# Transposed tiles of a gated adjacency matrix, taken by pairs of block rows

**Trace summary.** How to read it: one execution, slowest core, us unless ns; L and a number is a source line. 1 busy time by engine, 2 the same in 40 slices (tenths; PEclk the granted TensorE clock), 3 DMA queues, 4 the chain that set the end, 5 groups by cost and what they waited for, 6 DMA issues and landing times.

```text
span 184.7 us, 3043 instructions; the slowest of 8 cores (183.0 to 184.7 us)
## 1 busy us (share of the span) xinstructions
PE 154.3 (84%) x844; PEld 70.5 (38%) x848; DVE 101.9 (55%) x385; ACT 53.8 (29%) x137; POOL 45.6 (25%) x47
## 2 busy tenths in 40 slices
PE   0281477689979999999999999999999999999910
PEld 0150123245534565265333433433343435466610
DVE  2857788988648984272730075443045376017682
ACT  0655334556875998111100111000100110011000
POOL 2056014356443523403220012040004003002401
PEclk9997557999999999999999999999999999999995
DMA  5999999999999735999970000000000000000020
GB/s 71 264 320 317 339 323 332 323 312 307 323 327 292 206 43 150 308 293 337 317 297 20 0 0 0 4 0 0 0 0 0 4 2 0 0 4 0 0 85 28
DMA packets 12064, 27.46 MB, mean 149 GB/s; under 512 B 1808, under 2 KB 5136, under 8 KB 12048
## 3 DMA queue, kind: packets, MB, share of 16 engines
q1 hardware_dynamic: 12048, 27.27, 47.6%
HBM read 26.74 MB, written 0.52 MB: 148 GB/s over the span
## 4 chain that ended last, share of the span: by engine, by line
PE 65%; SPq 19%; DMA 8%; DVE 3%; issue 2%; POOLq 1%; ACT 0%; DVEq 0%; ACTq 0%
PE acc L405 41%; SPq L296 11%; DMA k_upper<-upper 8%; SPq L294 8%; PE acc L366 7%; PE turned L351 4%; PE gates L405 4%; PE turned L387 4%; PE acc L369 3%; PE gates L340 1%; PE turned L385 1%; POOLq L122 1%; DVE gates L643 0%; DVE k_upper L600 0%; DVE degree_h L624 0%
## 5 line engine op out<-in xcount | busy, mean ns | idle before, releaser
L405 PE MATMUL acc<-adjacency,k_upper 128*64 128x512 f32 (+1 forms) x384 | 77.2, 558 | 0.0
L405 PEld LDWEIGHTS acc<-adjacency,k_upper 128*64 128x64 f32 x384 | 27.9, 137 | 45.0 <-issue 42.6
L568 POOL TENSOR_TENSOR rstd<-variance,minus_half 128x8 f32<-128x8 f32 (+1 forms) x7 | 12.1, 1730 | 75.4 <-DVE variance L636 71.2
L696 DVE SCALAR_TENSOR_TENSOR k_upper<-turned,k_upper 128x64 f32<-128x64 f32 x48 | 7.5, 220 | 35.6 <-PE turned L387 35.5
L590 DVE TENSOR_TENSOR k_upper<-k_upper,adjacency 128x512 f32<-128x512 f32 (+3 forms) x29 | 20.6, 709 | 9.4 <-DMA k_upper<-upper 9.4
L475 ACT ACTIVATE gates<-gates 128x512 f32<-128x512 f32 (+3 forms) x40 | 20.7, 525 | 16.4 <-PE gates L340 12.4
L600 DVE SCALAR_TENSOR_TENSOR k_upper<-k_upper,gates 128x512 f32<-128x512 f32 (+3 forms) x40 | 23.6, 600 | 1.5 <-ACT gates L475 1.1
L340 PE MATMUL gates<-u_right,u_left 128*128 128x512 bf16 (+3 forms) x36 | 13.5, 386 | 11.7 <-DVE k_upper L600 11.2
L369 PE MATMUL acc<-k_upper,degree_h 128*64 128x512 f32 (+3 forms) x80 | 23.2, 585 | 0.0
L542 POOL TENSOR_TENSOR k_upper<-k_upper,adjacency 128x512 f32<-128x512 f32 x11 | 16.5, 1502 | 20.3 <-DMA k_upper<-upper 20.3
L488 ACT ACTIVATE product_out<-acc 128x512 f32<-128x512 f32 (+1 forms) x8 | 4.5, 568 | 56.0 <-PE acc L405 50.1
(11 more groups left out here) (65 smaller groups left out, 119.6 us busy)
## 6 DMA issues: line engine op xcount, KB each, us to landing
adjacency<-upper SPq DMA_DIRECT2D x10, 512.0 KB, 13.1
k_upper<-upper SPq DMA_DIRECT2D x10, 512.0 KB, 15.6
adjacency<-lower SPq DMA_DIRECT2D x8, 512.0 KB, 14.2
adjacency<-upper SPq DMA_DIRECT2D x2, 448.0 KB, 12.6
k_upper<-upper SPq DMA_DIRECT2D x2, 448.0 KB, 14.7
adjacency<-lower SPq DMA_DIRECT2D x2, 448.0 KB, 11.2
adjacency<-upper SPq DMA_DIRECT2D x2, 384.0 KB, 14.8
k_upper<-upper SPq DMA_DIRECT2D x2, 384.0 KB, 16.5
```

What stands on the lines that cost most here:

```text
L405: m = nc.tensor.matmul(acc_of(n)[a * C:(a + 1) * C, :], h[l][:, j * C:(j + 1) * C], Wt[:, j, c * CH + k0 * P:c * CH + k1 * P], start=(j == ...
```

**Starting point.**

- time, median of 3 runs: 185.49 us (185.0 to 185.9)
- the profiled execution: its time: 186.26 us
- its span (slowest core; all cores 183.0 to 184.7): 184.7 us
- TensorE busy: 154.3 us, 84%
- VectorE busy: 101.9 us, 55%
- ScalarE busy: 53.8 us, 29%
- GpSimd busy: 45.6 us, 25%
- HBM read: 26.74 MB

**Computes.**

```python
A = sigmoid(U @ U.T)
K = 0.5 * (adj + adj.T) * A            # symmetric
d = rsqrt(max(K.sum(-1), 1e-12))
h = relu(layernorm(x))
x = x + w_scale * (d[:, None] * K * d[None, :]) @ h
h = relu(layernorm(x))
for l in range(3):
    h = relu(layernorm(adj.T @ (h @ W[l]) + b[l] + h) * gamma[l] + beta[l])
x = x + h
```

**Change tried.** Before, a flip is one destination row n and one chunk of four source rows: up to four transposes into one PSUM bank and one copy of up to 512 columns. A full flip waits until all four source rows of the chunk are past, and one is placed in each slot from then on. After, a turn is two source rows (m, m + 1) and a pair of destination rows (n, n + 1): four transposes into one bank and two copies of 256 columns, one to each destination row (for the tile next to the diagonal, one transpose and one copy of 128). A turn is placed in the first slot after its last unit, at most two in a slot. The columns of row sums grow from 8 to 12 for each block row, and scratch data that lies in the lower part of `adjacency` at the start is moved next to the diagonal.

```diff
-    FLIPS_AT = [[] for _ in UNITS]
-    for n in range(T):
-        if n % TC:
-            FLIPS_AT[FIRST[n]].append((n, n // TC))
-    for b in range(1, NC):
-        slots = list(range(FIRST[TC * b], LAST[TC * b + TC - 1] + 1))
-        full = [(n, b - 1) for n in range(TC * b, T)]
-        for s, f in zip(slots, full):
-            FLIPS_AT[s].append(f)
+    TURN_NEEDS = []
+    for m in range(0, T, 2):
+        TURN_NEEDS.append((UNITS.index((m, (m + 1) // TC)), [(m + 1, m, 1)]))
+        for c in range((m + 1) // TC, NC):
+            to = range(max(m + 2, TC * c), TC * (c + 1))
+            for n in to[::2]:
+                TURN_NEEDS.append((UNITS.index((m + 1, c)), [(n, m, 2), (n + 1, m, 2)]))
+    TURNS_AT = [[] for _ in range(NU + 1)]
+    waiting = sorted(TURN_NEEDS, key=lambda turn: (turn[0], turn[1][0][0]))
+    for u in range(NU + 1):
+        for k in range(2):
+            if waiting and waiting[0][0] < u and (k == 0 or len(waiting) > 3 or LAST[waiting[0][1][0][0]] < u + 2):
+                TURNS_AT[u].append(waiting.pop(0)[1])
...
-        rows = sb("row_sums", [P, T, 2 * NC])
+        rows = sb("row_sums", [P, T, NC + HT])
...
+        def early(row, w, last=0):
+            end = row * P - last
+            return Wt[:, row, end - w:end]
...
-            def flip(f):
-                n, c = FLIPS[f]
-                at = flip_tiles(n, c)
-                pe.wait_ge(k_made, UNITS.index((at[-1], n // TC)) + 1)
+            def turn(f):
+                pe.wait_ge(k_made, turn_unit(f) + 1)
                 if f >= TURNED:
                     pe.wait_ge(flip_out, f - TURNED + 1)
-                for k, m in enumerate(at):
-                    t = nc.tensor.transpose(turned[:, f % TURNED, k * P:(k + 1) * P],
-                                            Kt[:, tile_at(m, n):tile_at(m, n) + P], ident[:, :])
+                at = 0
+                for n, first, k in TURNS[f]:
+                    for m in range(first, first + k):
+                        t = nc.tensor.transpose(turned[:, f % TURNED, at:at + P],
+                                                Kt[:, tile_at(m, n):tile_at(m, n) + P], ident[:, :])
+                        at += P
                 t.then_inc(flip_in, 1)
...
-            def flip_to_sbuf(f):
-                n, c = FLIPS[f]
-                cols = len(flip_tiles(n, c)) * P
+            def turn_to_sbuf(f):
                 act.wait_ge(flip_in, f + 1)
-                nc.scalar.activation(Wt[:, n, c * CH:c * CH + cols], turned[:, f % TURNED, 0:cols], ACT.Copy,
-                                     accum_out=rows[:, n, NC + c:NC + c + 1]).then_inc(flip_out, 1)
+                at = 0
+                for n, first, k in TURNS[f]:
+                    copy = nc.scalar.activation(Wt[:, n, first * P:(first + k) * P], turned[:, f % TURNED, at:at + k * P],
+                                                ACT.Copy, accum_out=rows[:, n, NC + first // 2:NC + first // 2 + 1])
+                    at += k * P
+                copy.then_inc(flip_out, 1)
```

More of the change, by code:

```diff
@@ L82, in unit_at, with turns_before, turns_needed, turn_unit @@
         return tile_at(m, first_tile(m, c))
-    def flip_tiles(n, c):
-        return range(TC * c, min(TC * (c + 1), n))
-    FLIPS_AT = [[] for _ in UNITS]
-    for n in range(T):
-        if n % TC:
-            FLIPS_AT[FIRST[n]].append((n, n // TC))
-    for b in range(1, NC):
-        slots = list(range(FIRST[TC * b], LAST[TC * b + TC - 1] + 1))
-        full = [(n, b - 1) for n in range(TC * b, T)]
-        for s, f in zip(slots, full):
-            FLIPS_AT[s].append(f)
[L97 to L104, removed]
+    TURN_NEEDS = []
[11 more added lines that the diff above has]
+                TURNS_AT[u].append(waiting.pop(0)[1])
+    TURNS = [turn for at in TURNS_AT for turn in at]
+    def turns_before(u):
+        return sum(len(at) for at in TURNS_AT[:u])
+    def turns_needed(n):
+        return 1 + max((f for f, turn in enumerate(TURNS) if n in [to for to, _, _ in turn]), default=-1)
+    def turn_unit(f):
+        return max(UNITS.index((m + k - 1, n // TC)) for n, m, k in TURNS[f])
     AIDED = [u for u, (m, c) in enumerate(UNITS) if u < 2 or (u % 3 == 2 and unit_cols(m, c) == CH and u < 34)]
@@ L157, in adjacency_mixer @@
         mean_all, var_all, rstd_all = (a.rearrange("p a t -> p (a t)") for a in (mean[:, :, :], var[:, :, :], rstd[:, :, :]))
[L160 to L164, removed]
+        def early(row, w, last=0):
+            end = row * P - last
+            return Wt[:, row, end - w:end]
+        UW = T * R
+        u_in = early(T - 3, UW).rearrange("p (t r) -> p t r", t=T)
+        u_rest = [early(T - 3, UW, (1 + m) * UW).rearrange("p (t r) -> p t r", t=T) for m in range(2)]
+        u_part = early(T - 3, 3 * UW // 2, 3 * UW).bitcast(bf16).rearrange("p (t m r) -> p t m r", t=T, m=3)
+        x_square = early(T - 4, T * C)
+        cat = [early(T - 1 - side, T * P // 2).bitcast(bf16).rearrange("p (t k) -> p t k", t=T) for side in range(2)]
         def freed(k):
@@ L454, in _ @@
                     gate(u + AHEAD)
-                turns = list(range(flips_before(u), flips_before(u + 1))) if u < NU else []
+                turns = list(range(turns_before(u), turns_before(u + 1))) if u < NU else []
                 shares = [(s, p) for s, halves in CONTRACT_AT[u] for p in halves]
@@ L463, in _ @@
                     if i < len(turns):
-                        flip(turns[i])
+                        turn(turns[i])
             pe.wait_ge(const_in, 16 * 6)
@@ L509, in _ @@
                     gate(u + AHEAD)
-                for f in range(flips_before(u), flips_before(u + 1)):
+                for f in range(turns_before(u), turns_before(u + 1)):
                     if f == 0:
                         act.wait_ge(x_var_made, 1)
-                    flip_to_sbuf(f)
+                    turn_to_sbuf(f)
             def first_square(q):
@@ L606, in sum_degree @@
                 dve.wait_ge(k_made, LAST[n] + 1)
-                if flips_needed(n):
-                    dve.wait_ge(flip_out, flips_needed(n))
+                if turns_needed(n):
+                    dve.wait_ge(flip_out, turns_needed(n))
                 nc.vector.tensor_reduce(deg[:, n:n + 1], rows[:, n, :], AX.X, ALU.add).then_inc(deg_summed, 1)
```

**Outcome.** Run time went down by 0.91%.

| | before | after |
|---|---|---|
| time, median of 19 runs | 185.49 us | 184.0 us |
| ratio, 95% interval | | 0.9909 (0.989 to 0.9928) |
| the profiled execution: its time | 186.26 us | 183.33 us |
| its span | 184.7 us | 181.8 us |
| ScalarE busy | 53.8 us | 58.1 us |

The change makes the kernel 0.91% faster by the ratio, 1.7 us of 185.49, with the interval clear of 1 (the two medians lie 1.5 us apart).

A forecast was written before the change was run, and what follows sets the result against it. The adjacency stream paces the stage until 53.7 us, TensorE from 56.6 us. 3.5 us for 24 fewer transposes, less 1.1 us for VectorE and loads, saves 2.4 us: 183.1 us, range 181.4 to 186.2.

The forecast's parts named there:

- The main cause: Build stage of the gated matrix, slots 28 to 39: TensorE work left there counts; transposes fall from 60 to 36.
- The first term of the sum: TensorE in slots 28 to 39: 24 fewer transposes at 0.147 us each take 3.5 us off the tail.
- The loss term: Tail and first layer: busy VectorE and late loads of the matrix's lower half take 1.1 us off the saving.
- no price to pay: ScalarE: 64 copies for 36 cost some 4 us, mostly before slot 28; from there it has less to do.
- The way to a slower kernel: Slots 5 to 8: 28 slow transposes delay gates, VectorE can't catch up; 2 us lag beyond the saving, 187 us.
- The clock: TensorE in slots 5 to 8: granted clock is 0.58, so each transpose takes about twice as long.

**Why the prediction was right in direction and the gain smaller.**

The forecast was 2.4 us faster, 183.1 us, from this sum: 24 transposes of 0.147 us leave the stretch in which TensorE is the pace (3.5 us), ScalarE's extra copies cost nothing there, and 1.1 us is lost to VectorE and to the loads of the lower half. Measured were 184.0 us and a ratio of 0.9909 (0.989 to 0.9928), 1.7 us faster.

**The main cause was named rightly.** The gain is the TensorE work taken out of the last 12 slots of the build stage, 60 tile transposes before and 36 after, and moved to where the stream of loads leaves TensorE idle. Two runs show it. With the new pair turns placed so late that 60 transposes stood there again, the kernel took 187.05 us, 0.65% above the kernel before. With everything as changed, but 24 transposes done twice in those slots, it took 185.63 us, the kernel before to 0.1%. The time from slot 28 to the first layer fell from 28.5 to 26.1 us with the change, and the three layers behind it take the same 77.2 us of multiplies and wait for nothing.

**The first term of the sum was too large.** A transpose in that stretch was priced at 0.147 us, a quarter of the 0.59 us that four of them took. The chain of waits of the kernel before also holds a row with four in 0.44 us:

```profile
57.72 0.59 PE turned L351 x4
...
59.64 0.44 PE turned L351 x4
```

From start to start a transpose takes 0.11 us when another follows; the rest of the 0.59 us belongs to the first (0.165 us) and the last (0.2 us) of a turn that stands between two contractions. Leaving 24 of them out saved 2.4 us of TensorE's time (7.4 us for the 60 of that stretch, 5.0 us for the 36 that are left, medians of the 8 cores), not 3.5. Doing 24 a second time added 2.2 us.

**The loss term was not found at work.** It was put at 1.1 us, for VectorE and for the loads. The stretch got shorter by 2.4 us, all that the transposes gave up, and TensorE's idle time in it is 0.3 us before and after.
- VectorE: with its additions cut to 16 columns in the last ten units the stretch got 0.2 us shorter, and VectorE only waited longer for ScalarE's sigmoids (2.3 us for 0.7).
- The lower half of the matrix: the first layer starts 2.6 us earlier (median of the cores) and its multiplies still never wait for a load.

So the forecast of 2.4 us for this stretch came true by luck: two errors of 1.1 us, a price too high and a loss that wasn't there, cancelled.

**The difference to the time is open.** 0.7 us lies between the 2.4 us of that stretch and the 1.7 us of the times. All kernels with the early turns show 0.4 to 0.7 us of it, those with late turns and the kernel before about none, so some 0.6 us seems to be lost outside the typical core's stretch: ahead of slot 28, or on single cores. With one copy per turn, for one, a single core's stretch was 27.1 us for 26.0, with 1.1 us of waits for VectorE's products. This is worked out from differences between a median time and one profiled execution each, and no run isolates it; spreading the bursts didn't bring it back.

**ScalarE.** That it has less to do in the tail, and so no price to pay, held: from slot 28 to the first layer it is busy for 14.26 us after and 16.11 us before, on the slowest cores, and one copy per turn instead of two changed nothing (0.9902 for 0.9909). The forecast had no word on how close ScalarE was before: with the old placement, splitting the wide copies alone cost 1.0 us (186.93 us, 0.56%). From copy to copy ScalarE takes 0.58 us for 512 columns and 0.36 us for 256, so a split adds 0.14 us. The Trainium skill, "ScalarE: Activation LUTs", section "Rules for kernel authors", gives about 0.83 ns per element beside a fixed part; the trace agrees, with 0.60 us for 512 columns and 0.38 us for 256 (0.22 us for 256 more, 0.86 ns each). The Trainium skill, "Perfetto Trace Analysis", section "Optimizing Scalar/DVE Operations", says that grouping into larger operations can help if the engine is saturated. The two runs fit that, though ScalarE was full in neither: between 56.6 and 73.2 us it was busy for 13.2 us with wide copies and 14.4 us with split ones in the old placement, where the split cost 1.0 us, and for 11.8 us in the new one, where grouping gained nothing. They don't differ in this alone, as 14 copies more stood in the last 12 slots in the one and 8 fewer in the other.

**The way to a slower kernel** was that bursts of 28 transposes in slots 5 to 8 would make VectorE lag and that it couldn't catch up. The lag came: the product of unit 18 starts 1.8 us later (41.9 for 40.1 us). It was gone by slot 28 (55.35 for 55.46 us), and with the bursts spread the ratio was 0.9904, the same. VectorE's busy share of 11.44 of 14 us was read as no room to catch up; but from 42 to 56.6 us it was busy for only 9.99 us before the change, and for 12.30 us after it.

**The clock.** That transposes take twice as long in the early stretch held: on all eight cores the bursts between 21 and 26 us ran at 0.21 us a transpose, and from 29 us on one took 0.11 us. For the stretch from 14 to 28 us the profile lists 0.57 to 0.64 of full speed for cores 2 to 7 before and 1.00 for cores 0 and 1, but this 1.00 can't be right: between 17 and 27 us the same gate multiply took 0.58 to 0.59 us on all eight cores, and 0.38 to 0.39 us on all of them from 32 us on. So no core was at full speed throughout, and what the low clock costs at the end no run shows. The time that the bursts lost by it was made up by slot 28.

**What to carry to other kernels.**

Where a stream paces the first part of a stage and one engine the rest, count that engine's instructions behind the point where the stream lets go, and take them forward even at a price on another engine: the extra copies that cost 1.0 us in the old placement cost nothing that was measured in the new one. Price what is removed by what one more of it adds in its place, and not by a group's time divided by its number: here four transposes took 0.59 us, but one more in a row took 0.11 us, so that 24 were worth 2.4 us of the stretch and not 3.5.

**What the runs showed of the hardware.**

A granted clock of 1.00 in the profile's rows can be wrong for an early stretch. From 14 to 28 us the kernel before has 1.00 on core 0 and 0.58 on core 2, but a bf16 gate multiply of 512 columns took the same on both, core 0 first:

```profile
14.00:28.00 14.00, 5.64 (x12) 1.45 (x14) 10.73 (x31) 5.67 (x12) 4.84 (x4) 1.00 0.99 328
...
23.47 0.59 PE L340 MATMUL gates<-u_right,u_left 128*128 128x512 bf16 x1 [2.05 <-DVE k_upper L600]
```

```profile
22.44 0.59 PE L340 MATMUL gates<-u_right,u_left 128*128 128x512 bf16 x1 [1.36 <-DVE k_upper L600]
```

From 32 us on the same multiply takes 0.38 to 0.39 us on both. The trace of core 0 has no record of the clock before 31.5 us, where that of core 2 has one of half speed from 16.3 to 30.0 us. The kernel after has the same on its core 4, listed at 1.00 with transposes of 0.21 us. So check an early clock by the time of an instruction that recurs.

A transpose of 128 x 128 in f32 takes 0.27 us by its record at full clock, but another can start 0.11 us after it; at half clock these are 0.42 and 0.21 us.

The copies on ScalarE come with a second instruction each that reads the row sum, 0.19 to 0.25 us long in the kernel after. The next copy starts about 0.09 us after the read has begun:

```profile
67.26 0.38 ACT L494 ACTIVATE adjacency<-turned 128x256 f32<-128x256 f32 x1
67.52 0.20 ACT L494 ACTIVATION_READ_ACCUMULATOR adjacency<-turned 128x1 f32 x1
67.61 0.38 ACT L494 ACTIVATE adjacency<-turned 128x256 f32<-128x256 f32 x1
```
